# Regrouped score matmuls, an attention reorder, and a new split of the expert work between the engines

**Profile.** How to read it: one execution, slowest core, us unless ns; L and a number is a source line. 1 busy time by engine, 2 the same in 40 slices (tenths; PEclk the granted TensorE clock), 3 DMA queues, 4 the chain that set the end, 5 groups by cost and what they waited for, 6 DMA issues and landing times. The chain is left out here.

```text
span 2409.2 us, 45748 instructions
## 1 busy us (share of the span) xinstructions
PE 2156.4 (90%) x16782; PEld 1609.0 (67%) x16782; DVE 1923.5 (80%) x2721; ACT 1304.8 (54%) x1504; POOL 973.5 (40%) x947
## 2 busy tenths in 40 slices
PE   1599999976999999999999999998699399999997
PEld 1365565545666666666666666665476399999997
DVE  6377878775988888888888888888365399999997
ACT  2233333326766767666676766663255266666663
POOL 2122222213233434333343323331146278877777
PEclk9699999988999999999999999999799699999999
DMA  5333333337666666666666666663311577777773
GB/s 143 101 123 149 122 149 122 149 116 183 172 162 159 159 169 160 158 150 162 161 159 163 167 149 147 166 148 81 107 48 68 189 225 216 217 225 225 211 217 94
DMA packets 372273, 372.90 MB, mean 155 GB/s; under 512 B 75963, under 2 KB 335803, under 8 KB 372091
## 3 DMA queue, kind: packets, MB, share of 16 engines
q1 hardware_dynamic: 345656, 350.54, 51.2%
q0 software_dynamic: 22240, 20.21, 4.6%
q10 hardware_dynamic: 4224, 0.07, 0.1%
HBM read 221.23 MB, written 83.40 MB: 126 GB/s over the span
## 5 line engine op out<-in xcount | busy, mean ns | idle before, releaser
L934 ACT ACTIVATE att_prob<-att_ps_s 128x1024 f32<-128x1024 f32 x256 | 255.5, 1023 | 329.5 <-DVE att_prob L1050 258.2
L1029 DVE SCALAR_TENSOR_TENSOR att_prob<-att_ps_g,att_prob 128x512 f32<-128x512 f32 x512 | 329.0, 684 | 83.4 <-PE att_ps_g L1175 80.7
L470 DVE TENSOR_REDUCE prj_top<-prj_ps_s 128x2 f32<-128x1024 f32 x256 | 301.1, 1218 | 96.7 <-PE prj_ps_s L582 96.7
L865 POOL TENSOR_TENSOR att_dist<-att_cm,centre 128x256 f32<-128x256 f32 x128 | 87.1, 699 | 584.5 <-DVE att_turn L1016 352.4
L1189 PE MATMUL att_ps_v<-att_prob,att_v 128*64 128x256 f32 x2048 | 280.9, 396 | 4.1 <-DVE att_acc L1038 4.1
L1175 PEld LDWEIGHTS att_ps_g<-att_wide,att_raw 64*128 64x128 f32 x4096 | 269.5, 188 | 14.2
L1175 PE MATMUL att_ps_g<-att_wide,att_raw 64*128 64x128 f32 x4096 | 270.7, 272 | 0.0
L1155 PE MATMUL att_ps_s<-att_q,att_k 64*128 64x256 f32 x2048 | 264.5, 377 | 0.0
L1050 DVE TENSOR_TENSOR att_prob<-att_prob 128x1024 f32<-128x1024 f32 x192 | 243.9, 1270 | 0.0
L1864 ACT ACTIVATE ex_hid<-ex_ps_h,ex_b 128x256 f32<-128x256 f32 x312 | 148.0, 475 | 172.4 <-PE ex_ps_h L1932 158.2
L1825 POOL TENSOR_TENSOR ex_w_lo<-ex_w,ex_w_hi 128x2048 fp32r<-128x2048 f32 x39 | 200.6, 5145 | 31.5 <-ACT ex_w_hi L1870 31.5
(11 more groups left out here) (281 smaller groups left out, 4962.9 us busy)
## 6 DMA issues: line engine op xcount, KB each, us to landing
ex_w<-in_w SPq DMA_DIRECT2D x78, 1024.0 KB, 5.4
att_raw<-att_feat SPq DMA_DIRECT2D x512, 128.0 KB, 3.3
att_k<-k_rows SPq DMA_DIRECT2D x64, 512.0 KB, 6.9
att_v<-v_rows SPq DMA_DIRECT2D x64, 512.0 KB, 5.6
q_rows<-prj_q_full SPq DMA_DIRECT2D x32, 512.0 KB, 2.7
k_rows<-prj_k_full SPq DMA_DIRECT2D x32, 512.0 KB, 3.5
v_rows<-prj_v_full SPq DMA_DIRECT2D x32, 512.0 KB, 4.4
att_q<-q_rows SPq DMA_DIRECT2D x16, 1024.0 KB
```

Of the source, the lines that this page charges most:

```text
L470: nc.vector.tensor_reduce(top[s.i][:, t, 2 * s.j:2 * s.j + 2], ps_s[t % 2][:], op=ALU.max, axis=AX).then_inc(max_done, 1)
L934: nc.scalar.activation(out, ps_s[q % 2][:].rearrange("p e (a s) -> p e a s", a=2), ACT.Exp).then_inc(exp_done, 1)
L1029: nc.vector.scalar_tensor_tensor(out=p, in0=ps_g[:, e, :].rearrange("p (h n) -> p h n", h=H), scalar=GEO_MIN, in1=p, op0=ALU.max, op1=ALU. ...
```

**Old kernel.**

| what | value |
|---|---|
| time, median of 3 runs | 2413.94 us (2411.02 to 2414.74) |
| the profiled execution, its own time | 2410.84 us |
| its span | 2409.2 us |
| busy in the span | PE 2156.4, DVE 1923.5, ACT 1304.8, POOL 973.5 us |
| 250 to 480 us (`project`), 230 us | PE 225.19 (952 matmuls), DVE 181.18, ACT 78.56, clock 1.00 |
| 1000 to 1500 us (`attend`), 500 us | PE 488.89 (4584), DVE 430.51, ACT 330.75, clock 1.00 |
| 1860 to 1930 us (`route` into `experts`), 70 us | PE 25.54 (162), DVE 25.87, ACT 19.52, clock 0.61 |
| 1930 to 2200 us (`experts`), 270 us | PE 261.24 (2193), DVE 260.60, ACT 172.89, POOL 213.21, clock 1.00 |
| one expert tile, first layer, 48 matmuls | from 2103.25 to 2108.91 us |
| the turning of the next tile's rows, 4 transposes | 0.44 us |
| second layer, 48 matmuls | 5.66 us |

**Computes.**

```python
q = (queries @ Wq.T + bq); k = (keys @ Wk.T + bk); v = (values @ Wv.T + bv)     # 16 heads of 64
a  = einsum('bhqd,bhkd->bhqk', q, k) / sqrt(64)
mn = softmax(log(clip(g, 1e-6)) + a)                    # g: from the boxes
x  = x + tanh(g_xattn) * (einsum('bhqk,bhkd->bqhd', mn, v) @ Wo.T + bo)
logits = silu(xf @ rw1 + rb1) @ rw2 + rb2               # xf: the rows of layernorm(x)
prob, index = softmax and indices of the 2 largest logits
for e in range(8):
    we = prob where index == e, else 0
    out += we[:, None] * (silu(xf @ w1[e] + b1[e]) @ w2[e] + b2[e])
x = x + tanh(g_ffn) * out
```

**Change tried.**

- `project`: the four score pieces of a step stand in two groups of two, one behind the first product and one in the middle of the third; before there were three groups (one, one, two).
- `attend`: in each piece of a unit, the tail pieces stand ahead of the next unit's scores.
- `route`: the first tile's weights and biases are loaded by SyncE and split by ScalarE and VectorE here; half of the padding stores go through ScalarE's queue; VectorE computes the tile's expert earlier in its chain.
- `experts`: the rest ("lo") of the second weight goes from GpSimd to VectorE, the two scalings of a tile's rows from VectorE to ScalarE (two tiles later), the split of the next tile's first weight into the middle of the first layer; the loop over pairs of tiles is written out.

```diff
 # project, TensorE
-                product(s, 0)
+                product(s, 0, (0, 1))
                 if begun:
-                    score(s.before(), 0)
+                    for t in (0, 1):
+                        score(s.before(), t)
 ...
-                product(s, 1)
-                if begun:
-                    score(s.before(), 1)
+                product(s, 1, (0, 1))
 ...
-                product(s, 2)
+                product(s, 2, (0,))
                 if begun:
                     for t in (2, 3):
                         score(s.before(), t)
+                product(s, 2, (1,))
 # attend, TensorE
                     if before.exists():
                         values(before, c)
-                    if nxt.exists():
-                        scores(nxt, c)
 ...
                         broadcast(r, c)
+                    if nxt.exists():
+                        scores(nxt, c)
 # route, SyncE
+            sp.wait_ge(step, TABLE)
+            first = sp.value_load(tile_expert[0:1, 0:1], min_val=0, max_val=E - 1)
+            sp.dma_start(ahead.w1[:], w1[bass.ds(first, 1)].rearrange("o (k p) n -> p (o k) n", p=P)).then_inc(ahead.rows_in, 16)
+            sp.dma_start(ahead.w2[:], w2[bass.ds(first, 1)].rearrange("o (j p) d -> p (o j) d", p=P)).then_inc(ahead.w2_in, 16)
 ...
             sp.wait_ge(ends_ready, 1)
-            for e in range(E):
+            for e in range(E // 2):
 # route, VectorE, at its end
+            for parts, whole, high, low in ((ahead.w1_p, ahead.w1, ahead.w1_high, ahead.w1_low),
+                                            (ahead.w2_p, ahead.w2, ahead.w2_high, ahead.w2_low)):
+                dve.wait_ge(high, 1)
+                nc.vector.tensor_tensor(parts[1][:], whole[:], parts[0][:].bitcast(F32), ALU.subtract).then_inc(low, 1)
 # route, ScalarE, at its end
+            act.wait_ge(ends_ready, 1)
+            for e in range(E // 2, E):
+                end = act.value_load(end_i[0:1, e:e + 1], min_val=REGION * e, max_val=REGION * e + TOK)
+                act.dma_start(xs_dram[bass.ds(end, SLOT_TILE), :].rearrange("(t p) d -> p t d", p=P), pad[:]).then_inc(pad_stored, 16)
+            act.wait_ge(ahead.rows_in, 16)
+            nc.scalar.copy(ahead.w1_p[0][:], ahead.w1[:]).then_inc(ahead.w1_high, 1)
+            act.wait_ge(ahead.w2_in, 16)
+            nc.scalar.copy(ahead.w2_p[0][:], ahead.w2[:]).then_inc(ahead.w2_high, 1)
 # experts, all engines
+        tiles = [Tile(n) for n in range(N_TILES)]
+        def every_tile(front, back):
             front(tiles[0])
-            for n in (1, 2):
+            for n in range(1, N_TILES):
                 front(tiles[n])
                 back(tiles[n - 1])
-            with eng.Fori(1, N_TILES // 2 - 1) as pair:
 ...
+            back(tiles[N_TILES - 1])
 # experts, GpSimd
-            def split(t):
-                pool.wait_ge(w2_high, t.n + 1)
-                nc.gpsimd.tensor_tensor(w2_p[t.i][1][:], w2_sb[t.i][:], w2_p[t.i][0][:].bitcast(F32), ALU.subtract).then_inc(w2_low, 1)
 # experts, ScalarE
+            def weigh(t):
+                act.wait_ge(y_sum, t.n + 1)
+                act.wait_ge(tail_in[t.i], t.loads(16))
+                for tb in range(TB):
+                    last = nc.scalar.activation(yt[t.i][:, tb, :], yt[t.i][:, tb, :], ACT.Copy, scale=tail[t.i][:, tb, 0:1])
+                last.then_inc(y_ready, 1)
 ...
+                    if j == 1 and t.n >= 2:
+                        weigh(tiles[t.n - 2])
+                    if j == NH // 2 - 1 and not t.last:
+                        split_first(t.next())
                 if not t.last:
-                    split_first(t.next())
+                    split_rows(t.next())
 # experts, VectorE
+                    if half == 0 and not t.last:
+                        split_first(t.next())
                 if not t.last:
-                    split_first(t.next())
+                    split_rows(t.next())
+                if t.n:
+                    dve.wait_ge(w2_high, t.n + 1)
+                    nc.vector.tensor_tensor(w2_p[t.i][1][:], w2_sb[t.i][:], w2_p[t.i][0][:].bitcast(F32), ALU.subtract).then_inc(w2_low, 1)
 ...
-                for tb in range(TB):
-                    last = nc.vector.tensor_scalar(yt[t.i][:, tb, :], yt[t.i][:, tb, :], tail[t.i][:, tb, 0:1], None, ALU.mult)
-                last.then_inc(y_ready, 1)
```

More of the change, by code:

```diff
@@ L559, in turn_maxima, with product @@
                 ins.then_inc(max_turned, 1)
-            def product(s, kind):
+            def product(s, kind, ks):
                 i = 3 * s.j + kind
[L563 to L566, removed]
+                if ks[0] == 0:
+                    wait(pe, full_ready, s.proj(kind) - 2)
+                for k in ks:
+                    for n, (a, c) in enumerate(((0, 0), (0, 1), (1, 0))):
                         if kind < 2:
@@ L572, in product @@
                             lhs, rhs = ct_p[s.i][a][:, k, t * P:(t + 1) * P], w_sb[2][c][:, k, half * 512:(half + 1) * 512]
-                        ins = nc.tensor.matmul(ps_p[i % 2][:], lhs, rhs, start=n == 0, stop=n == 3 * KD - 1)
-                        n += 1
-                ins.then_inc(proj_done, 1)
+                        ins = nc.tensor.matmul(ps_p[i % 2][:], lhs, rhs, start=k == 0 and n == 0, stop=k == KD - 1 and n == 2)
+                if ks[-1] == KD - 1:
+                    ins.then_inc(proj_done, 1)
             def score(s, t):
@@ L1287, in _, with route @@
                     last_rows(final.r, 1, t, (2 * i, 2 * i + 1))
-def route(nc, x1_dram, rw1, rb1, rw2, rb2, gate, xs_dram, tile_expert, tile_row):
+def route(nc, x1_dram, rw1, rb1, rw2, rb2, gate, xs_dram, ahead, w1, b1, w2, b2):
     COLS, QUARTERS = 32, 4
@@ L1299, in route @@
         m = Space(nc, ctx, "rt_")
+        tile_expert, tile_row = ahead.tile_expert, ahead.tile_row
         rw1_sb, rb1_sb = m.sb("rw1", [P, KD, HID]), m.sb("rb1", [P, HID // P])
@@ L1331, in route @@
         count, tiles, tiles_r, first = (m.sb(n, [P, E]) for n in ("count", "tiles", "tiles_r", "first"))
+        upto_e = m.sb("upto_e", [P, E])
         zeros = m.sb("zeros", [P, E])
@@ L1356, in route @@
         NH = HID // P
-        CHOSEN, PLACED = 4 + NB, 7
+        CHOSEN, PLACED, TABLE = 4 + NB, 7, 9
         block = ctx.enter_context(nc.Block())
@@ L1390, in _ @@
             sp.dma_start(xs_dram[SPARE:SPARE + SLOT_TILE, :].rearrange("(t p) d -> p t d", p=P), pad[:]).then_inc(pad_stored, 16)
+            sp.wait_ge(step, TABLE)
+            first = sp.value_load(tile_expert[0:1, 0:1], min_val=0, max_val=E - 1)
+            sp.dma_start(ahead.w1[:], w1[bass.ds(first, 1)].rearrange("o (k p) n -> p (o k) n", p=P)).then_inc(ahead.rows_in, 16)
+            sp.dma_start(ahead.w2[:], w2[bass.ds(first, 1)].rearrange("o (j p) d -> p (o j) d", p=P)).then_inc(ahead.w2_in, 16)
+            sp.dma_start(ahead.b1[:], b1[bass.ds(first, 1)].rearrange("o p j -> p (o j)")).then_inc(ahead.b1_in, 16)
+            sp.dma_start(ahead.b2[:], b2[bass.ds(first, 1)].rearrange("o d -> (o d)").partition_broadcast(P)).then_inc(ahead.b2_in, 16)
             sp.wait_ge(ends_ready, 1)
-            for e in range(E):
+            for e in range(E // 2):
                 end = sp.value_load(end_i[0:1, e:e + 1], min_val=REGION * e, max_val=REGION * e + TOK)
@@ L1584, in _ @@
             link(nc.vector.tensor_copy(count[:], ps_n))
-            link(nc.vector.tensor_tensor(end_f[:], count[0:1, :], base_f[0:1, :], ALU.add))
-            nc.vector.tensor_copy(end_i[:], end_f[:]).then_inc(ends_ready, 1)
             link(nc.vector.tensor_scalar(tiles[:], count[:], 1.0 / SLOT_TILE,
@@ L1590, in _ @@
             link(nc.vector.tensor_scalar(tiles[:], tiles_r[:], ROUND, float(SLOT_TILE), ALU.subtract, ALU.mult))
-            link(nc.vector.tensor_tensor_scan(out=first[:], data0=tiles[:], data1=zeros[:], initial=0.0,
+            link(nc.vector.tensor_tensor_scan(out=upto_e[:], data0=tiles[:], data1=zeros[:], initial=0.0,
                                               op0=ALU.add, op1=ALU.add))
-            link(nc.vector.tensor_scalar(valid[:], tile_f[:], first[0:1, E - 1:E], None, ALU.is_lt))
-            link(nc.vector.tensor_tensor(first[:], first[:], tiles[:], ALU.subtract))
+            link(nc.vector.tensor_tensor(first[:], upto_e[:], tiles[:], ALU.subtract))
             link(nc.vector.tensor_tensor(reached[:], first[0:1, :].unsqueeze(1).to_broadcast([1, N_TILES, E]),
                                          tile_f[:].unsqueeze(2).to_broadcast([1, N_TILES, E]), ALU.is_le))
+            link(nc.vector.tensor_reduce(te_f[:], reached[:, :, 1:E], op=ALU.add, axis=AX))
+            link(nc.vector.tensor_copy(tile_expert[:], te_f[:]))
+            link(nc.vector.tensor_tensor(end_f[:], count[0:1, :], base_f[0:1, :], ALU.add))
+            nc.vector.tensor_copy(end_i[:], end_f[:]).then_inc(ends_ready, 1)
+            link(nc.vector.tensor_scalar(valid[:], tile_f[:], upto_e[0:1, E - 1:E], None, ALU.is_lt))
```

(116 more changed lines are left out.)

3 lines of the change are left out of this document (2 added, 1 removed).

**Estimate beforehand.** VectorE was taken to set the experts' pace, with TensorE bounding the tile after the change. Savings of 21 (experts) + 8 (first weights) + 4 (loop's end) + 13 (project) + 2 (attend) = 48 us gave 2366 us, range 2342 to 2395.

**Outcome.** Faster: a run takes 3.4% less time than it did.

| | before | after |
|---|---|---|
| time, median | 2412.84 us (4 runs, 2411.02 to 2414.74) | 2331.03 us (4 runs, 2327.96 to 2336.93) |
| span of the profiled execution | 2409.2 us | 2335.2 us |
| busy PE / DVE / ACT / POOL | 2156.4 / 1923.5 / 1304.8 / 973.5 us | 2105.3 / 1819.3 / 1309.8 / 779.1 us |

The ratio is 0.9663 (95% interval 0.9647 to 0.9678): 3.4% faster.

The account below looks back on a forecast made before the run.

Parts of the forecast that it names:

- the projection: In `project`, one excursion into scores fewer over 63 steps: up to 24 us, counted as 13 us off.
- attention: In `attend`, the order of scores and tail pieces moves small waits of TensorE: 2 us off.
- the experts with their end: In `experts`, TensorE bounds the tile, 21 us off over 38 tiles; the issue gap at the loop's end goes, 4 us.
- the first tile's weights: Between `route` and `experts`, weights loaded and split under the scatter leave only the rows' load, turn and split: 8 us off.
- 0.55 us a tile: In `experts`, the saving from 12.3 us to TensorE's about 11.75 us a tile; over 38 tiles about 21 us.
- 5.1 us of scalings: In `experts`, two scalings taken from VectorE were said to free about 5.1 us of it a tile.
- 9.9 us of work for VectorE: In `experts`, VectorE's need a tile after losing two scalings and gaining a second weight rest at 2.29 us.
- a 4.9 us gap near the end: At the end of the experts' loop, a single issue gap that should go with the loop: 4 us off.
- the discount: In `project`, up to 24 us cut to 13 because two maxima in a row on VectorE leave little slack.

**Why it came out faster than predicted.**

The prediction took 48 us off the time; the measurement took off 82 (74 between the traces). The direction was right. Undone one at a time in the changed kernel, three parts cost 35 us (both moves between the experts' engines), 27 us (the projection's three score groups) and 23 us (attention's old order), in sum 85 us against the 82. Three terms of the prediction were too small: the projection (13 us counted, 25 measured), attention (2 counted, 11 or more measured) and the experts with their end (21 + 4 counted, 31.5 measured). One was too large, the first tile's weights (8 counted, 2.3 measured).

**Main cause, first part: a GpSimd instruction that held VectorE up (31.5 us of the traces' 74).** The prediction said that VectorE bounds a tile of the experts and that TensorE would after the change, at about 11.75 us. That step held: the median tile took 12.43 us before and 11.70 after. Its saving was mis-sized: 0.55 us a tile, 21 us, from a stretch of 12.3 us tiles, where the whole stage averaged 0.70, 26.5 us. The reason given was wrong in a part: the prediction took 5.1 us of scalings for VectorE's own work, and the weight's rest (the "lo" part of the second weight) for a new cost. Its 9.9 us of work for VectorE also does not follow from its terms (12.3 - 5.1 + 2.29 = 9.5); the trace after has 9.3, and all of these lie below TensorE's 11.7.

The two moves, together and one at a time, show what it was. With both moves the kernel took 2331.0 us; with the scalings alone put back on VectorE 2331.9, each scaling 0.35 us; with the weight's rest alone put back on GpSimd 2350.7; with both put back 2366.3. So the rest's move off GpSimd brought the whole gain, and beside it the scalings' move adds nothing. The scalings' move alone brought 16 of the 35 us: it too brings the median tile to 11.70 us, but other instructions of VectorE are then held up in a few tiles, and the last rest is still waited for at the end. The Trainium skill's page "SBUF — State Buffer", section "Who interferes with whom", says that VectorE and GpSimd share a pair of SBUF ports, and that whichever issues first keeps it for the whole instruction; of VectorE's instructions it names copies, casts and tensor_scalar, which can enter two-port modes, and, against a GpSimd instruction that reads SBUF, those with two SBUF inputs. The traces agree: a 0.35 us scaling took up to 4.9 us, and a 1.23 us subtraction 6.43 us, beside a GpSimd subtraction of 5.1 to 5.2 us.

The prediction also put a 4.9 us gap near the end down to the loop's exit. The gap went (5.0 us at the end), but it was TensorE's wait for the last rest on GpSimd, which ended 0.10 us before the last tile's second layer began. With the loop written out and the engines' roles put back the gap was there again, and the first-layer stretch took 477.4 us against 478.0 with the loop.

**Second part: the projection's score groups (25 us).** The step that failed is the discount, the largest error of the prediction. It worked out 0.39 us for each excursion of TensorE into the 64-row scores, up to 24 us in all, and cut it to 13 because VectorE's maxima might not keep up. They did: TensorE's waits for them fell from 5.0 to 2.2 us. With three groups put back the kernel took 2358.0 us, 27 more, of which 24.8 in this stage; with four 2376.1, 45 more, of which 37.5 in this stage.

**Third part: attention's order (11 us by the traces; 23 when undone).** The prediction looked for waits only and counted 2 us. TensorE's own time fell instead, by 19.0 us, and 8 us of new waits took a part of it back. A piece with projections or row sums takes 0.20 us less, and so does one with reciprocals where it meets no wait; the new order has one change of matmul shape fewer. The Trainium skill's page "TensorEngine Tiling (Array Packing)", section "Key Properties", says that changing the tiling mode drains TensorE. The traces agree that a change costs time, and price it: about 0.2 us a change, 0.37 to 0.41 us for an excursion there and back. The prediction had that price from the projection's step and did not apply it one stage later. With the new order attention took 1095.8 to 1102.4 us in six traces, with the old one 1109.7 and 1116.1, so 11 and 16 us (the sum by pieces) are one result; why the timed difference of 23 us is larger was not settled.

**Too large: the first tile's weights (2.3 us, not 8).** Splitting them under the scatter did save their time behind `route`. But the second weight, issued at 1833.13 us, was split only from 1849.63, and the padding stores, issued beside these loads, landed later after their issue than before (10.7 us against 5.7 for the last one). `route` ended 3.1 us later than before, and TensorE waited as long for its first rows (31.9 us against 31.3). Which of the two held `route` was not tried.

Some 3 us at the start, ahead of any changed line, and the spread of the runs (9 us) remain without a cause; the same start took 98.5 to 100.5 us in all seven traces of the changed kernel and its variants.

**What to carry to other kernels.**

Before moving work off a full engine, look at the least, median and most of its costliest instruction. A mean far over the median is a sign that some of them wait for a neighbour, and the timeline shows for which; moving the neighbour can be worth more than moving what it holds up. In a stage bound by TensorE, count the changes of matmul shape (rows and columns in use) and price one from a step without waits, then apply that price to every stage that the change reorders. Work that is loaded early still has to finish before the stage that hides it can end.

**What was not expected of the hardware.**

- VectorE's record of an instruction includes the time that it is held up by GpSimd. With both moves undone VectorE was busy for 451.1 of 477.4 us; in a 310 us stretch of it 50 scalings took 131 us, which at 0.35 us each would be 17.5.
- Not all of VectorE is held up. With the rest alone back on GpSimd, 57 subtractions and additions of VectorE that read one operand from PSUM began in the middle of GpSimd's instruction and took their usual 0.68 to 0.69 us. Two subtractions with both operands in SBUF, whose records begin 0.23 and 0.24 us ahead of GpSimd's, took 6.44 and 6.43 us, while 21 that began 0.24 us or more ahead took 1.22 to 1.23. So the order of the records alone does not tell who was held up when they begin this close together.
- A wait of TensorE can cost more than its length: behind one of 4.79 us the granted clock was 0.50 (1.2 of 2.4 GHz) for about 5 us, and a first layer took 8.64 us in place of 5.65.
- A change of column shape seems to cost TensorE like a change of row shape. Values (128 rows, 64 columns) take about 1.01 us up to the next start, both when scores of 64 rows follow (843.66 to 844.68) and when projections of 128 rows and 128 columns do (820.43 to 821.44). If columns cost nothing, the new order would save two changes, some 0.4 us a piece, where 0.20 were measured. No run tried columns alone.
